# Last tile of a transformer layer with two layer norms: the first 256 columns are normalised by Pool instead of ScalarE

## The chip, the cores and the metric

The kernel runs as one program on all 8 cores of one Trainium2 chip. Each core works on one batch row of the input (2048 positions of 1024 features) and exchanges nothing with the others. The metric is the device time in microseconds (us) of the slowest core; the times given are medians of several runs.

The engines of a core are called here PE or TensorE (matmuls), DVE or VectorE, ACT or ScalarE, POOL or Pool (GpSimd) and SP (SyncE, which here only issues DMAs). An engine's name with a q behind it (SPq, ACTq) is its sequencer, which among other things issues DMAs.

## The reference

One attention block and one linear block, each with a residual and a layer norm behind it:

```python
# attention
q = x @ w_q.T + b_q ; k = x @ w_k.T + b_k ; v = x @ w_v.T + b_v
k_full = concat([k_0, k]) ; v_full = concat([v_0, v])      # one sink position
out = softmax(q @ k_full.T) @ v_full
x1 = layernorm(x + (x + out))
# feed-forward with a low-rank addition
W_eff = W + up_aux @ (lora_up @ (lora_down @ down_aux))
x2 = layernorm(x1 + (x1 @ W_eff.T + b))                    # the output
```

`layernorm` subtracts the mean of a row's 1024 features and divides by the root of their variance plus 1e-5. The change touches only the division and subtraction of the second layer norm, for one tile.

## The kernel before, in words

The 2048 positions of a core are 16 tiles (`NT`) of 128 rows by 1024 float32 columns. A tile lives in one of eight ring buffers (`RING`); tile 15, the last, is in `RING[7]`. Each engine has its own instruction list, written out by hand; an engine executes its list in order, and engines wait for each other on semaphores (`wait_ge`, `then_inc`).

The first 60 us or so make the projections. Then a loop over the 16 tiles runs the scores, the softmax, the product with the values (matmuls of line 460), the first layer norm, the feed-forward product (line 473, and line 490 for the last tile), the residual, and the second layer norm. Stores of finished tiles are issued by SP in tile order.

The second layer norm of tiles 0 to 12 is done by ScalarE (`rstd2`, `shift2`, `norm2`): a squared sum (line 771), the logarithm (775), the reciprocal root `R2` (778), the shift `NM2` = -mean times root (783), and the normalising activation over 1024 columns (801). Tiles 13 and 14 get their root from ScalarE too, but Pool normalises them (line 962) from `MN2`, the negated mean, and `R2`.

The last tile is handled on its own, since nothing comes behind it that could hide it. `ffn_end` on TensorE makes it in four quarters of 256 columns. `z_end` on DVE adds each quarter to the residual (626) and takes its statistics (629), joins them (631, `MV2`: mean and variance), and writes the negated mean `MN2` (633). `shift_end` on ScalarE makes the root `R2` (790, 793) and then the shift `NM2` (783). Once the root is there, the 1024 columns are normalised by two engines at a time: DVE takes columns 512 to 1023 and then 256 to 511 (two instructions of line 637), ScalarE takes columns 0 to 255 (line 801). Three DMAs store them: SP issues the two pieces of DVE (line 246, 256 KB and 128 KB), ScalarE's own queue issues its piece (line 854, 128 KB). At the end SP waits until every store has landed (line 249), and the program is over.

Semaphores of that place: `v_ag2` (mean and variance joined), `v_mn2` (negated mean), `a_ln2` and `a_r2` (logarithm and root), `a_n2` (shift), `a_out` (a tile normalised by ScalarE), `g_out` (by Pool), `v_out` (a piece by DVE), `q_out` (a store landed).

Of the kernel before, what the change touches and what calls it, by code (L numbers as in the profile page):

```python
# [9 lines left out]
AF = mybir.ActivationFunctionType  # L10

S = 2048
D = 1024
NT = 16
# [3 lines left out]
NS = 8  # L18
# [24 lines left out]
def build_nc():  # L43
# [21 lines left out]
    def at(name, cols, dt, off):  # L65
        return nc.alloc_sbuf_tensor_at(name, [128, cols], dt, offset=off)

    def region(nbytes):
        off = top[0]
        top[0] += (nbytes + 31) // 32 * 32  # L70
        return off
# [13 lines left out]
    RING = [at(f"ring{i}", D, F32, o_pt + 16384 + i * 4096) for i in range(NS)]  # L85
# [48 lines left out]
    MN2 = at("MN2", 16, F32, region(64))  # L134
# [7 lines left out]
    def bank(b, n=1):  # L142
# [30 lines left out]
    a_lora, a_ln1, a_r1, a_n1, a_x1b, a_ln2, a_r2, a_n2, a_out = (  # L173
        sem(n) for n in ("a_lora", "a_ln1", "a_r1", "a_n1", "a_x1b", "a_ln2", "a_r2", "a_n2",
                         "a_out"))
    v_mn1, v_mn2, v_out, g_out = (sem(n) for n in ("v_mn1", "v_mn2", "v_out", "g_out"))
# [3 lines left out]
    with nc.Block() as blk:  # L180
# [526 lines left out]
        def _(ac):  # L707
# [73 lines left out]
            def shift2(i):  # L781
                ac.wait_ge(a_r2, i + 1)
                ac.activation(NM2[:, i:i + 1], MN2[:, i:i + 1], AF.Copy,
                              scale=R2[:, i:i + 1]).then_inc(a_n2, 1)

            def shift_end():

                i = NT - 1
                ac.wait_ge(v_ag2, 1)
                ac.activation(LN2[:, i:i + 1], MV2[:, 1:2], AF.Ln,  # L790
                              bias=EPSC[:, 1:2], scale=1.0).then_inc(a_ln2, 1)
                ac.wait_ge(a_ln2, i + 1)
                ac.activation(R2[:, i:i + 1], LN2[:, i:i + 1], AF.Exp,
                              scale=-0.5).then_inc(a_r2, 1)
                ac.wait_ge(v_mn2, i + 1)
                shift2(i)

            def norm2(i):
                ac.wait_ge(a_n2, i + 1 if i < NT - 1 else NT - 2)
                w = D if i < NT - 1 else 256  # L800
                ac.activation(RING[i % NS][:, 0:w], RING[i % NS][:, 0:w], AF.Identity,  # L801
                              bias=NM2[:, i:i + 1], scale=R2[:, i:i + 1]).then_inc(a_out, 1)

            ac.wait_ge(q_xp[0], 16)
# [32 lines left out]
            for i in range(2, NT):  # L837
                if 3 <= i < NT - 1:
                    rstd2(i - 3)
                    shift2(i - 3)  # L840
                    norm2(i - 3)
                if i + 2 < NT:
                    pexp(i + 2)
                rstd1(i)
                x1b(i)
            rstd2(NT - 4)
            shift2(NT - 4)
            norm2(NT - 4)
            for i in range(NT - 3, NT - 1):
                rstd2(i)  # L850
            shift_end()
            norm2(NT - 1)
            ac.wait_ge(a_out, NT - 2)
            ac.dma_start(out_d[(NT - 1) * 128:NT * 128, 0:256],
                         RING[NS - 1][:, 0:256]).then_inc(q_out[NS - 1], 16)

# [1 line left out]
        def _(g):  # L858
# [97 lines left out]
            add_bias(NT - 1)  # L956


            for i in range(NT - 3, NT - 1):
                g.wait_ge(v_mn2, i + 1)  # L960
                g.wait_ge(a_r2, i + 1)
                g.tensor_scalar(RING[i % NS][:, :], RING[i % NS][:, :], MN2[:, i:i + 1],
                                R2[:, i:i + 1], OP.add, OP.mult).then_inc(g_out, 1)

    return nc
# [83 lines left out]
```

## Time and profile before

| what | us |
|---|---|
| three runs, median | 272.06 |
| three runs, lowest and highest | 271.89, 272.71 |
| the profiled execution, its own time | 272.39 |
| its span on the slowest core (core 3), first to last instruction | 270.2 |
| spans of the eight cores | 268.9 to 270.2 |
| TensorE busy in the span | 260.1 (96%) |
| Pool busy | 189.9 (70%) |
| DVE busy | 169.6 (63%) |
| ScalarE busy | 157.9 (58%) |

The span is what the trace covers, and 2.2 us of the profiled execution lie around it. TensorE has work nearly all the time: its last matmul begins before 264.5 us, and what follows, some 6 us, is the tail in which the last tile is normalised and stored. The shares of busy time tell nothing of this tail; it is read from the order of the last instructions and from the DMA queues.

### The profile page before, as it was taken

The numbers are of one execution on the slowest core, as the hardware profiler recorded it, in microseconds if no ns is written. First come the engines' busy times: TensorE is split into PE (matmuls) and PEld (weight loads), VectorE is DVE, ScalarE is ACT, GpSimd is POOL, SyncE is SP. The second block draws the span as 40 slices with busy tenths as digits, with TensorE's granted clock in tenths as the row PEclk, the third lists the DMA queues.
The fourth block names the chain that finished last, engine by engine and source line by source line (L and its number), as shares of the span: only waits on it lengthen the run. The fifth ranks groups of instructions, "written<-read, shape, count | busy, mean of one in ns | idle before, by whom it ended". The sixth has DMA issues, their size and how long they took to land.

```text
span 270.2 us, 4318 instructions; the slowest of 8 cores (268.9 to 270.2 us)
## 1 busy us (share of the span) xinstructions
PE 260.1 (96%) x1270; PEld 117.6 (44%) x1270; DVE 169.6 (63%) x296; ACT 157.9 (58%) x269; POOL 189.9 (70%) x134
## 2 busy tenths in 40 slices
PE   7699999999999999999999999999999999999991
PEld 2244444434444444444444444444444444444460
DVE  0470427336898678297786876858768577622454
ACT  3370000761424357388888787787877878764672
POOL 7980000277793707999999999979797797978551
PEclk9999999999999999999999999999999999999998
DMA  6999999899969926625598587585975936441145
GB/s 152 147 166 162 172 153 178 189 244 175 119 120 314 224 42 116 119 41 155 136 178 233 145 164 192 112 208 147 167 189 113 206 116 116 124 110 45 35 143 207
DMA packets 61270, 41.06 MB, mean 152 GB/s; under 512 B 52010, under 2 KB 52266, under 8 KB 61248
## 3 DMA queue, kind: packets, MB, share of 16 engines
q1 hardware_dynamic: 55504, 30.81, 47.9%
q0 software_dynamic: 5600, 9.86, 23.9%
q8 instruction: 10, 0.16, 0.2%
q10 hardware_dynamic: 144, 0.13, 0.1%
q14 instruction: 12, 0.10, 0.1%
HBM read 28.62 MB, written 8.39 MB: 137 GB/s over the span
## 4 chain that ended last, share of the span: by engine, by line
PE 92%; DMA 3%; DVE 2%; issue 1%; ACT 1%; DVEq 0%; SPq 0%; ACTq 0%
PE PB L460 41%; PE PB L290 20%; PE PB L473 19%; PE PB L427 5%; PE PB L280 3%; DMA stg<-wvP 3%; PE PB L282 3%; DVE PB L562 1%; PE PB L370 1%; PE PB L441 1%; DVE ST L629 0%; DVEq L628 0%; DVE ring L626 0%; DVE ring L609 0%; DVE WV L642 0%
## 5 line engine op out<-in xcount | busy, mean ns | idle before, releaser
L460 PE MATMUL PB<-VH,pt 128*128 128x512 bf16 x512 | 113.0, 379 | 0.0
L460 PEld LDWEIGHTS PB<-VH,pt 128*128 128x128 bf16 x512 | 50.0, 98 | 60.5 <-issue 0.3
L290 PE MATMUL PB<-WV,XT 128*128 128x512 bf16 x256 | 56.4, 379 | 2.3 <-DVE WV L642 2.1
L473 PE MATMUL PB<-WEFF,x1t 128*128 128x512 bf16 x240 | 53.9, 379 | 0.0
L589 DVE SCALAR_TENSOR_TENSOR ring<-PB,RLH,ring 128x512 f32<-128x512 f32 x32 | 23.8, 751 | 28.4 <-PE PB L460 17.0
L742 ACT ACTIVATE p<-PB,NM 128x2048 bf16<-128x2048 f32 x16 | 31.4, 1965 | 16.1 <-DVE NM L573 16.1
L914 POOL TENSOR_TENSOR ring<-ring,VT 128x1024 f32<-128x1024 f32 x16 | 37.7, 2354 | 3.3 <-POOL VT L910 3.3
L934 POOL TENSOR_TENSOR ring<-ring,BB 128x1024 f32<-128x1024 f32 x16 | 37.7, 2355 | 2.4
L290 PEld LDWEIGHTS PB<-WV,XT 128*128 128x128 bf16 x256 | 24.7, 98 | 32.7 <-issue 3.6
L562 DVE SCALAR_TENSOR_TENSOR PB<-KB,QC,PB 128x2048 f32<-128x2048 bf16 x16 | 37.6, 2348 | 0.6 <-PE PB L427 0.5
L901 POOL TENSOR_TENSOR ring<-ring,BVB 128x1024 f32<-128x1024 f32 x16 | 37.6, 2355 | 0.0
L569 DVE TENSOR_REDUCE M<-PB 128x1 f32<-128x2048 f32 x16 | 36.6, 2291 | 1.1
L473 PEld LDWEIGHTS PB<-WEFF,x1t 128*128 128x128 bf16 x240 | 23.5, 98 | 28.3
L931 POOL TENSOR_SCALAR ring<-ring,R,NM 128x1024 f32<-128x1024 f32 x16 | 19.2, 1197 | 22.3 <-ACT x1b L766 22.3
L751 ACT ACTIVATE x1b<-ring,MN 128x1024 bf16<-128x1024 f32 x16 | 18.4, 1149 | 23.3 <-DVE MN L596 23.3
L609 DVE SCALAR_TENSOR_TENSOR ring<-PB,ring 128x512 f32<-128x512 f32 x30 | 20.6, 692 | 17.5 <-PE PB L473 17.5
L897 POOL DMA_DIRECT2D WEFF<-WT x8 | 7.1, 1046 | 34.7 <-ACT WEFF L735 31.9
L766 ACT ACTIVATE x1b<-ring,NM,R 128x1024 bf16<-128x1024 f32 x16 | 19.8, 1240 | 1.7 <-ACT NM L761 0.4
L910 POOL TENSOR_SCALAR VT<-V0B,PS,RLH 128x1024 f32<-128x1024 f32 x16 | 19.2, 1198 | 0.0
L771 ACT ACTIVATE SQ<-ring,MN 128x1024 bf16<-128x1024 f32 x15 | 17.0, 1134 | 1.2 <-DVE MN L616 1.2
L556 DVE TENSOR_TENSOR VH<-PB,spl 128x512 bf16<-128x512 f32 x18 | 11.6, 686 | 9.7 <-PE PB L290 9.5
L801 ACT ACTIVATE ring<-ring,NM,R 128x1024 f32<-128x1024 f32 (+1 forms) x14 | 16.7, 1196 | 1.3
(86 smaller groups left out, 219.8 us busy)
## 6 DMA issues: line engine op xcount, KB each, us to landing
out<-ring SPq DMA_DIRECT2D x15, 512.0 KB, 2.9
ring<-x SPq DMA_DIRECT2D x14, 512.0 KB, 5.3
XT<-xP POOLq DMA_DIRECT2D x15, 256.0 KB, 23.2
WEFF<-WT POOLq DMA_DIRECT2D x8, 256.0 KB, 12.0
WV<-wvP POOLq DMA_DIRECT2D x7, 256.0 KB, 17.5
ring<-x POOLq DMA_DIRECT2D x2, 512.0 KB, 36.0
WQK<-wqkP POOLq DMA_DIRECT2D x2, 288.0 KB, 27.1
stg<-xP SPq DMA_DIRECT2D x1, 512.0 KB, 4.5
```

Source lines behind the costliest of these rows:

```text
L290: return te.matmul(bank(b), XT[:, o:o + 128], WV[:, (n * ND + c) * 512:(n * ND + c + 1) * 512], start=(c == first), stop=(c == last))
L460: ins = te.matmul(bank(4 + n), PT[i % 4][:, c * 128:(c + 1) * 128], VH[:, c * D + n * 512:c * D + (n + 1) * 512], start=(c == 0), stop=(c ...
L473: ins = te.matmul(bank(6 + n), X1T[i % 4][:, c * 128:(c + 1) * 128], WEFF[:, c * D + n * 512:c * D + (n + 1) * 512], start=(c == 0), stop= ...
L562: ve.scalar_tensor_tensor(bank(0, 4), KB[:, :], QC[:, j:j + 1], bank(0, 4), OP.mult, OP.add)
L569: ve.reduce_max(M2[:, 2 * j:2 * j + 1], bank(0, 4), axis=AX)
L589: ve.scalar_tensor_tensor(RING[i % NS][:, sl], bank(4 + n), RLH[:, i:i + 1], RING[i % NS][:, sl], OP.mult, OP.add, accum_out=SY[:, 2 * i + ...
L609: ve.scalar_tensor_tensor(RING[i % NS][:, sl], bank(6 + n), 1.0, RING[i % NS][:, sl], OP.mult, OP.add, accum_out=SZ[:, 2 * i + n:2 * i + n ...
L742: ac.activation(P[j % 2][:, :], bank(0, 4), AF.Exp, bias=NM[:, j:j + 1], scale=1.0, accum_out=LACC[:, j:j + 1]).then_inc(a_exp, 1)
L766: ac.activation(X1B[i % 2][:, :], RING[i % NS][:, :], AF.Identity, bias=NM1[:, i:i + 1], scale=R1[:, i:i + 1]).then_inc(a_x1b, 1)
L901: g.tensor_tensor(RING[i % NS][:, :], RING[i % NS][:, :], BVB[:, :], OP.add).then_inc(g_xb, 1)
L914: g.tensor_tensor(RING[i % NS][:, :], RING[i % NS][:, :], VT[:, :], OP.add).then_inc(g_xs, 1)
L934: g.tensor_tensor(RING[i % NS][:, :], RING[i % NS][:, :], BB[:, :], OP.add).then_inc(g_yb, 1)
```

## The change

For the last tile, columns 0 to 255 are no longer normalised by ScalarE but by Pool, as the third turn of the loop that already normalises tiles 13 and 14 there. Pool waits for the negated mean and the root and writes (x + `MN2`) * `R2`, 256 columns wide. ScalarE no longer makes the shift `NM2` of the last tile, and no longer waits for `v_mn2` there. The store of these columns stays in ScalarE's queue, and now waits for `g_out`, which is Pool's third piece. `norm2` loses its special case. DVE's two pieces and their stores by SP are as before.

```diff
@@ shift_end, norm2 (ScalarE)
                 ac.activation(R2[:, i:i + 1], LN2[:, i:i + 1], AF.Exp,
                               scale=-0.5).then_inc(a_r2, 1)
-                ac.wait_ge(v_mn2, i + 1)
-                shift2(i)
-
             def norm2(i):
-                ac.wait_ge(a_n2, i + 1 if i < NT - 1 else NT - 2)
-                w = D if i < NT - 1 else 256
-                ac.activation(RING[i % NS][:, 0:w], RING[i % NS][:, 0:w], AF.Identity,
+                ac.wait_ge(a_n2, i + 1)
+                ac.activation(RING[i % NS][:, :], RING[i % NS][:, :], AF.Identity,
                               bias=NM2[:, i:i + 1], scale=R2[:, i:i + 1]).then_inc(a_out, 1)
@@ end of ScalarE's list
             shift_end()
-            norm2(NT - 1)
-            ac.wait_ge(a_out, NT - 2)
+            ac.wait_ge(g_out, 3)
             ac.dma_start(out_d[(NT - 1) * 128:NT * 128, 0:256],
                          RING[NS - 1][:, 0:256]).then_inc(q_out[NS - 1], 16)
@@ end of Pool's list
-            for i in range(NT - 3, NT - 1):
+            for i in range(NT - 3, NT):
+                w = 256 if i == NT - 1 else D
                 g.wait_ge(v_mn2, i + 1)
                 g.wait_ge(a_r2, i + 1)
-                g.tensor_scalar(RING[i % NS][:, :], RING[i % NS][:, :], MN2[:, i:i + 1],
+                g.tensor_scalar(RING[i % NS][:, 0:w], RING[i % NS][:, 0:w], MN2[:, i:i + 1],
                                 R2[:, i:i + 1], OP.add, OP.mult).then_inc(g_out, 1)
```

The end of ScalarE's list before, from the logarithm of tile 14 on. The names are those of the program, with a buffer number behind them; `ring_63` is the last tile's buffer.

```order
L775 ACTIVATE LN_136<-VS_129,EPSC 128x1 [waits a_sq2]
L778 ACTIVATE R_137<-LN_136 128x1 [waits a_ln2]
L790 ACTIVATE LN_136<-MV_134,EPSC 128x1 [waits v_ag2]
L793 ACTIVATE R_137<-LN_136 128x1 [waits a_ln2]
L783 ACTIVATE NM_138<-MN_135,R_137 128x1 [waits v_mn2,a_r2]
L801 ACTIVATE ring_63<-ring_63,NM_138,R_137 128x256 [waits a_n2]
L854 DMA out<-ring_63 128x256 [waits a_out]
```

The same place of ScalarE's list in the changed kernel.

```order
L775 ACTIVATE LN_136<-VS_129,EPSC 128x1 [waits a_sq2]
L778 ACTIVATE R_137<-LN_136 128x1 [waits a_ln2]
L790 ACTIVATE LN_136<-MV_134,EPSC 128x1 [waits v_ag2]
L793 ACTIVATE R_137<-LN_136 128x1 [waits a_ln2]
L849 DMA out<-ring_63 128x256 [waits g_out]
```

Two activations are gone, and the DMA stands right behind the root, with a wait for Pool.

The end of Pool's list before.

```order
L931 TENSOR_SCALAR ring_63<-ring_63,R_132,NM_133 128x1024 [waits a_x1b]
L934 TENSOR_TENSOR ring_63<-ring_63,BB 128x1024 [waits g_x1]
L962 TENSOR_SCALAR ring_61<-ring_61,MN_135,R_137 128x1024 [waits v_mn2,a_r2]
L962 TENSOR_SCALAR ring_62<-ring_62,MN_135,R_137 128x1024 [waits v_mn2,a_r2]
L180 UNCONDITIONAL_BRANCH
```

The same place of Pool's list in the changed kernel.

```order
L926 TENSOR_SCALAR ring_63<-ring_63,R_132,NM_133 128x1024 [waits a_x1b]
L929 TENSOR_TENSOR ring_63<-ring_63,BB 128x1024 [waits g_x1]
L958 TENSOR_SCALAR ring_61<-ring_61,MN_135,R_137 128x1024 [waits v_mn2,a_r2]
L958 TENSOR_SCALAR ring_62<-ring_62,MN_135,R_137 128x1024 [waits v_mn2,a_r2]
L958 TENSOR_SCALAR ring_63<-ring_63,MN_135,R_137 128x256 [waits v_mn2,a_r2]
L180 UNCONDITIONAL_BRANCH
```

One instruction of 256 columns is added at the very end. The lists of TensorE, DVE and SP are the same in both kernels.

## Rows read from the trace of the kernel before

**Rows 1.** The slowest core: span, and mean granted clock of TensorE
```profile
core 3: 270.2 us, clock 0.995
```

**Rows 2.** Chain that ended last, in time: start us, us, what
```profile
266.24 0.21 ACT R L793
...
266.53 0.30 ACT NM L783
...
266.92 0.60 ACT ring L801
```

**Rows 3.** Timeline of the tail: start us, us, engine, line, operation
```profile
266.55 0.87 DVE L637 TENSOR_SCALAR ring<-ring,MV,R 128x512 f32<-128x512 f32 x2 [0.54 <-ACT R L793]
...
267.16 0.33 SPq L246 DMA_DIRECT2D out<-ring  x1
...
267.59 0.38 SPq L246 DMA_DIRECT2D out<-ring  x1
267.60 0.39 ACTq L854 DMA_DIRECT2D out<-ring  x1
```

**Rows 4.** DMA issues, 265 to 268 us: KB, median us from issue to landing
```profile
out<-ring SPq DMA_DIRECT2D x1, 256.0 KB, 2.1
out<-ring SPq DMA_DIRECT2D x1, 128.0 KB, 2.2
out<-ring ACTq DMA_DIRECT2D x1, 128.0 KB, 2.4
```

**Rows 5.** SP's last line: ns of one, first and last start us
```profile
L249 SPq EVENT_SEMAPHORE  x8: 17/17/17, 268.0 to 270.0; - x8
```

**Rows 6.** Stretches of the tail; the last three columns: TensorE clock, DMA share, GB/s
```profile
267.90:268.00 0.10, 0.00 (x0) 0.00 (x0) 0.00 (x0) 0.00 (x0) 0.00 (x0) 0.50 0.21 82
...
268.00:269.50 1.50, 0.00 (x0) 0.00 (x0) 0.00 (x0) 0.00 (x0) 0.00 (x0) 0.50 0.95 339
...
269.50:269.60 0.10, 0.00 (x0) 0.00 (x0) 0.00 (x0) 0.00 (x0) 0.00 (x0) 0.50 0.22 72
```

**Rows 7.** DMA queues, 268.8 to 268.9, then 268.9 to 269.0: packets, MB, share
```profile
q1 hardware_dynamic: 35, 0.03, 91.0%
...
q10 hardware_dynamic: 11, 0.01, 31.6%
```

**Rows 8.** Pool's groups by shape: busy us, mean ns, idle before
```profile
L914 POOL TENSOR_TENSOR ring<-ring,VT 128x1024 f32<-128x1024 f32 x16 | 37.7, 2354 | 3.3 <-POOL VT L910 3.3
...
L931 POOL TENSOR_SCALAR ring<-ring,R,NM 128x1024 f32<-128x1024 f32 x16 | 19.2, 1197 | 22.3 <-ACT x1b L766 22.3
...
L926 POOL TENSOR_TENSOR VH<-vtmp,spl 128x512 bf16<-128x512 f32 x6 | 7.5, 1266 | 6.5 <-ACT vtmp L731 6.5
...
L941 POOL TENSOR_SCALAR BVB<-BVB 128x1024 f32<-128x1024 f32 x1 | 2.8, 2786 | 0.5 <-POOL V0B L939 0.5
```

**Rows 9.** Timeline where Pool normalises tiles 13 and 14: start us, us
```profile
260.59 0.20 ACT L778 ACTIVATE R<-LN 128x1 f32<-128x1 f32 x1
...
260.97 1.20 POOL L962 TENSOR_SCALAR ring<-ring,MN,R 128x1024 f32<-128x1024 f32 x1 [1.65 <-ACT R L778]
...
264.13 1.19 POOL L962 TENSOR_SCALAR ring<-ring,MN,R 128x1024 f32<-128x1024 f32 x1 [1.97 <-ACT R L778]
```

**Rows 10.** DVE's groups by shape: busy us, mean ns, idle before
```profile
L637 DVE TENSOR_SCALAR ring<-ring,MV,R 128x512 f32<-128x512 f32 x1 | 0.5, 545 | 0.5 <-ACT R L793 0.5
...
L637 DVE TENSOR_SCALAR ring<-ring,MV,R 128x256 f32<-128x256 f32 x1 | 0.4, 407 | 0.0
```

**Rows 11.** Timeline of the start, Pool and DVE: start us, us
```profile
8.08 0.65 POOL L865 DMA_DIRECT2D WV<-wvP  x1
8.60 0.83 POOL L862 DMA_DIRECT2D XT<-xP  x1
...
9.41 1.08 POOL L862 DMA_DIRECT2D XT<-xP  x2
...
8.61 0.69 DVE L642 CAST WV<-stg 128x1024 bf16<-128x1024 f32 x1 [6.87 <-DMA stg<-wvP]
```

## The prediction, made before the changed kernel had run

> **What bounds the kernel now.** The cores come first: the time is that of the slowest, core 3, with a span of 270.2 us [rows 1]; the others lie down to 268.9. Their spans differ by more than anything the change can move, but the tail is alike on each, so what it gains or loses on one it does on all. Then the chain of waits: TensorE holds it nearly to the end, and nothing that the change touches comes before the last matmul. Its last links are all on ScalarE: the root (written at 266.45), the shift, the normalising of 256 columns, which ends at 267.52 [rows 2]. Beside it DVE normalises its 768 columns from 266.55 to 267.42 [rows 3].
>
> The chain view stops at the last compute instruction, so the rest is read from the stores. SP issues 256 KB at 267.16 and 128 KB at 267.59, ScalarE's queue issues 128 KB at 267.60 [rows 3]. They land 2.1, 2.2 and 2.4 us later [rows 4], thus at 269.3, 269.8 and 270.0. The last is ScalarE's, and SP's final wait is over at 270.0 [rows 5], 0.2 us ahead of the end of the span.
>
> Why do 128 KB take as long as 256 KB? The 16 DMA engines answer: they begin at about 267.95, are busy to 95% from 268.0 to 269.5 at 339 GB/s, and run dry by 269.6 [rows 6]. Three stores of 512 KB together are served there without a gap, and ScalarE's queue (q10) sends its first packets only after 268.9, while SP's (q1) had the engines nearly to itself up to there [rows 7]. So the end is made of three terms: the first store's issue at 267.16 plus 0.8 us to its packets, 1.6 us in which 512 KB drain, and 0.4 us from the last packet to the landing. 267.16 + 0.8 + 1.6 + 0.4 = 270.0. ScalarE's piece is in this sum only if its packets are ready too late to fill the drain.
>
> **The change part by part.** Removed from ScalarE: the shift (0.30 us) and the 256-column activation (0.60 us), with a gap of 0.08 us in front of each: from the root at 266.45 to 267.52 it is 1.07 us. ScalarE's wait for the negated mean goes with them; the shift began 0.08 us after the root, the gap that every step here has, so the mean was there already and the wait is worth nothing.
>
> Added on Pool, the start: for tile 13 Pool begins 0.18 us after the root is written (260.79 to 260.97) [rows 9]. Here that gives 266.45 + 0.18 = 266.63. Pool is through with tile 14 at 264.13 + 1.19 = 265.32 [rows 9], so no queue stands in front.
>
> Added on Pool, the duration: the same operation over 1024 columns takes 1.20 us [rows 8]. No row has it at 256. Scaled by columns it is 0.30 us, and this is the low end, since it leaves no fixed part. For the fixed part the nearest rows are the two-input operation at 1024 and 512 columns, 2354 and 1266 ns [rows 8]: 1088 ns for 512 columns, so 178 ns are fixed. With that, 256 columns take 0.178 + (1.197 - 0.178) / 4 = 0.43 us. The high end is half of the 512-column row, 0.63 us. I take 0.43, since both of its parts come from Pool's own rows; an estimate.
>
> Added, the neighbour: Pool would run just while DVE runs its two instructions. These cost 545 and 407 ns for 512 and 256 columns [rows 10], so 138 ns for 256 columns more, 0.54 ns a column. The trace has one more place where DVE is as fast as that from SBUF to SBUF: a cast of 1024 columns in 0.69 us at 8.61, at most 0.68 ns a column. Pool was issuing DMAs then, one each 0.52 us; the one that began at 8.60 held up the next until 9.41, which is 0.81 us later and 0.1 us behind DVE's end at 9.30 [rows 11]. One row, but it speaks for Pool standing still while DVE goes at that rate. DVE starts at 266.55, 0.08 us before Pool would. So I take it that Pool gets its turn only after DVE's second instruction at 267.42: end at 267.42 + 0.43 = 267.85, with the ends 267.72 and 268.05. If Pool isn't held up, it ends at 266.63 + 0.43 = 267.06.
>
> The Trainium skill, page "SBUF — State Buffer", section "Who interferes with whom", has the rule behind that row: DVE in a two-port mode and GpSimd share a port pair, whoever issues first has it for its whole instruction, and the other waits. By that rule the late end is the one to take.
>
> The store: ScalarE's queue issues 0.08 us behind what it waits for (267.52 to 267.60), and its issue costs the same as before. Issue at 267.93 (267.80 to 268.13) in the late case, 267.14 in the early one, against 267.60 before. What does being 0.33 us later cost? The packets need between 0.8 us (SP's first store) and 1.35 us (q10: 267.60 to 268.95) to begin, 128 KB at 339 GB/s take 0.39 us, and the landing is 0.4 us behind. From 267.93 that is 269.5 to 270.1, against 270.0 before: the engines are busy with SP's 384 KB until 267.95 + 1.2 = 269.15, and the store's 0.39 us follows these or fits between. So the cost of being late lies between nothing and 0.1 us, and with the high end of Pool's duration at 0.3 us. SP's 128 KB, on the other hand, has less company and may land a little before 269.8. I take no change for the late case: the drain of 512 KB from the same start, with the same tail, sets the end.
>
> In the early case ScalarE's 128 KB are issued at 267.14, which is 0.02 us before SP's first store. The drain begins 0.02 us sooner and still has 512 KB. The end moves by 0.02 us, not by the 0.46 us that the issue has gained.
>
> Pool's new instruction has nothing queued behind it, and ScalarE's new wait for Pool has only the DMA behind it. TensorE, DVE and SP have the same lists. All that comes before 266.4 us is as before.
>
> **Sum.** The profiled execution: 272.39 us, span 270.2, 2.2 around it. Change -1.07 + 1.40 (the piece) on ScalarE's path, 0.0 at the end. The profiled run is 0.3 us above the median of 272.06, so against the median the forecast is 272.06 + 0.0, say 272.1 us.
>
> **The rivals.**
>
> *A. The paths of the instructions count, not the drain, and Pool runs at once.* Then each store keeps its own time to landing. ScalarE's lands at 267.14 + 2.4 = 269.5, and the last is SP's second at 269.8: a gain of 0.2 us, 271.8 us. For it: the chain as the profile draws it. Against: engines at 95% for 1.5 us, and rows 11.
>
> *B. The paths count, and Pool is held up.* ScalarE's store is issued at 267.93 and takes 2.4 us again: 270.3, a loss of 0.3 us, 272.4 us (by the ends of Pool's duration, 0.2 to 0.5 us). A variant of it: Pool gets in between DVE's two instructions at 267.10, runs to 267.53, DVE's second then ends at 267.94 and SP's second store is issued at 268.01 and lands at 270.2, also 0.2 us late. For it: 1.35 us from issue to the first packet on q10 may be that queue's own cost and not the others' work. The rule of the Trainium skill's page "SBUF — State Buffer", taken with the chain alone, ends here.
>
> *C. Slower beyond the measurement: Pool's instruction is dear.* The line 941 is a one-input operation of 1024 columns as well and takes 2.79 us, 1.59 us more than line 931 [rows 8]; if the last one carried such a surcharge and is held up by DVE, Pool ends at 267.85 + 1.59 = 269.44 and the store, issued at 269.52, lands 1.6 to 2.15 us later, 271.1 to 271.7: a loss of 1.1 to 1.7 us, 273.2 to 273.8. It decides from the point at which the issue is later than 268.4 (from there even the short time to landing, 0.8 + 0.39 + 0.4, ends after 270.0), and it exceeds what a measurement can tell from an issue at 268.7 to 269.2 on. Against it: line 962 has the very form of the new instruction and took 1.20 us on tile 13.
>
> *D. Nothing reaches the slowest core's time,* since cores differ by up to 1.3 us for reasons ahead of the tail: the same time as the forecast.
>
> **How the numbers follow.** The forecast, with D: 0.60. A: 0.14. B: 0.22. C: 0.04. A measurement of this kernel can tell about 0.3%, 0.8 us, from no change. The forecast, A and B all lie inside that; only C and the scatter of the medians themselves lie outside. That gives faster by over 0.3% 0.02, within 0.3% 0.94, slower by over 0.3% 0.04. The range has to hold A to B, 271.8 to 272.4, and to this comes the scatter of the runs of one kernel, 271.89 to 272.71 in three, which a median of a few runs feels by perhaps 0.3 us on either side: 271.5 to 272.8. C stays out.
>
> **What the profile after would show.** Right: the last three stores still keep the DMA engines at 0.9 or more from about 268.0 to 269.5, SP's final wait ends 3.5 to 3.7 us after the root is written (270.0 - 266.45 = 3.55 before), and Pool's new instruction ends 0.3 us or more after DVE's second. If Pool ends 0.6 us after the root instead, the step on the neighbour was wrong and the end should still not move by more than 0.1 us; if it moves by 0.2 us, A is right and the drain doesn't bind. If q10's first packets come 1.35 us after its issue again and the DMA engines stand idle before them, B is right. A prediction of no change fails if Pool's instruction lasts over 0.9 us after DVE's end, or if anything ahead of 266.4 us differs.

## The result, and the profile after

| | before | changed | note |
|---|---|---|---|
| median, us | 272.27 | 273.0 | 22 runs each, taken together |
| ratio | | 1.0025 | 95% interval 1.0014 to 1.0036 |
| span of the slowest core, profiled | 270.2 (core 3) | 271.5 (core 1) | |

The changed kernel is slower by 0.7 us (0.0025 x 272.27). The forecast was no change, 272.1, with a range up to 272.8. The median lies 0.2 us above that range, and the loss is clear of zero. One of the changed kernel's 22 runs, at 278.82 us, had four cores in a state with a lower clock, and the ratio leaves it out.

The spans of two different cores can't be compared: what comes ahead of the tail makes them differ by more than the loss. The moment from which the change can act is the end of the root (line 793, 266.45 us in [rows 2], 266.92 on core 1 after the change). All that follows is counted from it.

The timeline of the tail of the changed kernel, core 1 (start us, us, engine, line, operation), answers to [rows 3]:

```profile
266.72 0.20 ACT L793 ACTIVATE R<-LN 128x1 f32<-128x1 f32 x1
...
267.04 1.04 DVE L637 TENSOR_SCALAR ring<-ring,MV,R 128x512 f32<-128x512 f32 x2 [0.55 <-ACT R L793]
267.10 0.83 POOL L958 TENSOR_SCALAR ring<-ring,MN,R 128x256 f32<-128x256 f32 x1 [1.30 <-ACT R L793]
...
267.65 0.33 SPq L246 DMA_DIRECT2D out<-ring  x1
...
268.00 0.41 ACTq L849 DMA_DIRECT2D out<-ring  x1
...
268.14 0.33 SPq L246 DMA_DIRECT2D out<-ring  x1
```

Pool begins 0.18 us after the root, as for tile 13, and ends 1.01 us after it (267.93). ScalarE's queue issues at 1.08 instead of 1.15 us after the root, SP's second store at 1.22 instead of 1.14. So the piece is ready a little sooner than before, and another one a little later. The same instructions by shape (busy us, mean ns) show what that is:

```profile
L958 POOL TENSOR_SCALAR ring<-ring,MN,R 128x256 f32<-128x256 f32 x1 | 0.8, 826 | 1.3 <-ACT R L793 1.3
L637 DVE TENSOR_SCALAR ring<-ring,MV,R 128x256 f32<-128x256 f32 x1 | 0.6, 576 | 0.0
L637 DVE TENSOR_SCALAR ring<-ring,MV,R 128x512 f32<-128x512 f32 x1 | 0.5, 547 | 0.5 <-ACT R L793 0.5
```

DVE's first piece took what it took before, its second 576 instead of 407 ns [rows 10]. Now the stores: landings, SP's final wait, and the DMA engines in stretches (columns as in [rows 6]):

```profile
out<-ring SPq DMA_DIRECT2D x1, 256.0 KB, 2.1
out<-ring ACTq DMA_DIRECT2D x1, 128.0 KB, 2.2
out<-ring SPq DMA_DIRECT2D x1, 128.0 KB, 2.3
```

```profile
L249 SPq EVENT_SEMAPHORE  x8: 17/17/17, 268.5 to 270.5; - x8
```

```profile
268.40:268.50 0.10, 0.00 (x0) 0.00 (x0) 0.00 (x0) 0.00 (x0) 0.00 (x0) 1.00 0.21 82
268.50:270.00 1.50, 0.00 (x0) 0.00 (x0) 0.00 (x0) 0.00 (x0) 0.00 (x0) 0.97 0.97 339
270.00:270.10 0.10, 0.00 (x0) 0.00 (x0) 0.00 (x0) 0.00 (x0) 0.00 (x0) 0.50 0.21 72
```

The same picture as in [rows 6], 0.5 us later, as the root is (266.92 against 266.45): 339 GB/s without a gap, and SP's wait ends 3.6 us after the root (270.5 - 266.92), against 3.55 before. Counted from the root, all of the output has landed as early as before. But the span goes on for 1.0 us behind that wait; before it was 0.2 us. What waits there is told by the view of waits on SP's sequencer (in total, times, longest), first of the kernel before, from 266 us on:

```profile
SPq L249 <- DMA out<-ring: 1.6, 1, 1.6
SPq L245 <- DVE ring L637: 1.4, 1, 1.4
SPq L180 <- PEq L180: 0.2, 1, 0.2
```

and of the changed kernel:

```profile
SPq L249 <- DMA out<-ring: 1.6, 1, 1.6
SPq L245 <- DVE ring L637: 1.4, 1, 1.4
SPq L180 <- PEq L180: 0.9, 1, 0.9
```

Line 180 is the end of the block, where the engines meet: each drains (waits until its own work is done) and then signals the others. The view names PEq as what ended SP's wait, but its rows per engine say who was late (ns of one, first and last start us; PEldq is TensorE's sequencer), before, core 3:

```profile
L180 POOLq EVENT_SEMAPHORE  x2: 17/17/17, 270.1 to 270.1; - x2
L180 PEldq DRAIN  x1: 2155/2155/2155, 262.2 to 262.2; - x1
L180 POOLq DRAIN  x1: 4592/4592/4592, 264.1 to 264.1; - x1
L180 DVEq DRAIN  x1: 844/844/844, 266.6 to 266.6; - x1
L180 ACTq DRAIN  x1: 112/112/112, 268.0 to 268.0; - x1
L180 SPq DRAIN  x1: 7/7/7, 270.0 to 270.0; - x1
L180 SPq EVENT_SEMAPHORE  x1: 17/17/17, 270.2 to 270.2; - x1
```

and after, core 1:

```profile
L180 POOLq EVENT_SEMAPHORE  x2: 17/17/17, 271.3 to 271.4; - x2
L180 PEldq DRAIN  x1: 2155/2155/2155, 262.7 to 262.7; - x1
L180 POOLq DRAIN  x1: 4224/4224/4224, 267.1 to 267.1; - x1
L180 DVEq DRAIN  x1: 1012/1012/1012, 267.1 to 267.1; - x1
L180 ACTq DRAIN  x1: 112/112/112, 268.4 to 268.4; - x1
L180 SPq DRAIN  x1: 7/7/7, 270.5 to 270.5; - x1
L180 SPq EVENT_SEMAPHORE  x1: 17/17/17, 271.4 to 271.4; - x1
```

Pool's drain begins as soon as its last instruction has been handed out. Before, it ended at 264.1 + 4.6 = 268.7, which is 3.4 us after Pool's last instruction (265.32) and 1.3 us ahead of SP. After, it ends at 267.1 + 4.2 = 271.3, again 3.4 us after Pool's last instruction (267.93), but now 0.8 us behind SP. TensorE, DVE and ScalarE are through by 264.9, 268.1 and 268.5. So Pool ends the program. The change put 256 columns on the one engine that takes 3.4 us to finish.

Neither the list of busy groups nor the chain of waits shows this, since a drain is not busy time. The chain of the changed kernel ends on DVE's drain of the same line, an engine that was through 3 us before.

### The profile page after: what moved, and what is told of

It is laid out like the page before. It is cut to its first block, busy times and chain, and to the rows that moved or that the text cites. A ratio compares the mean times of both kernels' runs of the same rounds, so it can differ in the third digit from the quotient of the medians.

```text
span 271.5 us, 4316 instructions; the slowest of 8 cores (269.6 to 271.5 us)
## 1 busy us (share of the span) xinstructions
PE 261.3 (96%) x1270; PEld 117.9 (43%) x1270; DVE 169.7 (63%) x296; ACT 157.5 (58%) x267; POOL 190.7 (70%) x135
## 3 DMA queue, kind: packets, MB, share of 16 engines
q0 software_dynamic: 5600, 9.86, 24.1%
## 4 chain that ended last, share of the span: by engine, by line
PE 91%; DMA 3%; DVE 3%; DVEq 1%; issue 1%; ACT 0%; SPq 0%; ACTq 0%
PE PB L460 41%; PE PB L290 20%; PE PB L473 19%; PE PB L427 5%; PE PB L280 3%; DMA stg<-wvP 3%; PE PB L282 3%; DVE PB L562 1%; PE PB L370 1%; PE PB L441 1%; DVE ST L629 0%; DVEq L628 0%; DVE ring L626 0%; DVE WV L642 0%; DVE ring L609 0%
## 5 line engine op out<-in xcount | busy, mean ns | idle before, releaser
L290 PE MATMUL PB<-WV,XT 128*128 128x512 bf16 x256 | 56.4, 379 | 1.6 <-DVE WV L642 1.4
L609 DVE SCALAR_TENSOR_TENSOR ring<-PB,ring 128x512 f32<-128x512 f32 x30 | 20.6, 692 | 17.5 <-PE PB L473 17.5
L797 ACT ACTIVATE ring<-ring,NM,R 128x1024 f32<-128x1024 f32 x13 | 16.2, 1243 | 1.2
```

The lines of the kernel that those rows point to most:

```text
L290: return te.matmul(bank(b), XT[:, o:o + 128], WV[:, (n * ND + c) * 512:(n * ND + c + 1) * 512], start=(c == first), stop=(c == last))
L609: ve.scalar_tensor_tensor(RING[i % NS][:, sl], bank(6 + n), 1.0, RING[i % NS][:, sl], OP.mult, OP.add, accum_out=SZ[:, 2 * i + n:2 * i + n ...
```

## The experiments

**The quantity.** For each kernel five moments were read on each of the eight cores from the timeline, the rows of line 180 and those of SP's final wait, counted from the end of the root; the table has the medians over the cores, in us. The last column is the second less the first, taken core by core. The views give the starts of drains and waits and the spans to 0.1 us, so a difference of 0.05 us between two cells means little.

| kernel | Pool's last instruction ends | Pool's drain ends | SP's final wait ends | span ends | Pool's drain beyond its last instruction |
|---|---|---|---|---|---|
| before | -1.10 | 2.24 | 3.56 | 3.84 | 3.34 |
| changed | 1.00 | 4.38 | 3.58 | 4.57 | 3.38 |
| p_early | -0.46 | 2.86 | 3.59 | 3.88 | 3.32 |
| p_late | 1.20 | 4.55 | 3.60 | 4.80 | 3.35 |
| pool_behind | 1.71 | 5.08 | 3.58 | 5.31 | 3.37 |
| a_drain | 1.00 | 1.06 | 3.56 | 3.83 | 0.06 |
| a_drain_gap | 1.00 | 1.07 | 3.58 | 3.83 | 0.08 |
| a_drain_first | 1.00 | 1.72 | 3.54 | 3.84 | 0.72 |
| small_first | -1.13 | 2.22 | 3.50 | 3.79 | 3.34 |
| dve_all | -1.12 | 2.24 | 3.54 | 3.84 | 3.36 |

**p_late: one tiny instruction on Pool, late.** Is it Pool's drain, or the data that Pool now handles?

```diff
 (kernel before, end of Pool's list)
+            g.wait_ge(v_out, 2)
+            g.memset(WZ[:, 0:1], 0.0)
```

> The kernel before, with one more instruction on Pool: a memset of one column of a tile that nobody reads any more, behind DVE's last instruction. ScalarE keeps its 256 columns, and Pool touches no data of the last tile. Theory (Pool's drain): at the end of the program Pool's sequencer needs 3.4 us behind Pool's last instruction before the engines can meet, and this is now last. The memset ends some 1.25 us after the root, the drain 3.4 us later, the span 0.17 us behind that: 4.8 us after the root against 3.75 before, so +1.0 us, 0.4% slower (ratio 1.004). Rival (the stores, or DVE and Pool in each other's way): nothing of that is changed here, ratio 1.000, and SP's final wait still ends the program.

Ratio 1.0034 (1.0015 to 1.0052). Pool's instruction and its drain, core 1:

```profile
267.50 0.10 POOL L965 MEMSET WZ<- 128x1 bf16 x1 [2.20 <-DVE ring L637]
```

```profile
L180 POOLq DRAIN  x1: 3447/3447/3447, 267.5 to 267.5; - x1
```

An instruction of 0.10 us, which nobody needs, makes the span end 0.96 us later (4.80 against 3.84 after the root). Pool touches no data of the last tile here, its work is tiny and DVE is not in its way, and still the span is longer: what counts is the moment at which Pool has its last instruction.

**p_early: the same instruction ahead of the root.**

```diff
 (kernel before, end of Pool's list)
+            g.wait_ge(v_ag2, 1)
+            g.memset(WZ[:, 0:1], 0.0)
```

> The same memset, but let go by the joined mean and variance, 0.7 us ahead of the root. Theory (Pool's drain): the memset ends some 0.4 us ahead of the root, the drain 3.0 us after it, which is still ahead of SP's final wait at 3.55 us: ratio 1.000. Rival (any instruction more on Pool at the end costs, wherever it stands): as slow as with the late memset, 1.002 to 1.004.

Ratio 1.0005 (0.9988 to 1.0022). The drain ends 2.86 us after the root and is covered by the stores. That speaks against a cost for one Pool instruction more as such. The timing alone wouldn't quite exclude the rival's 1.002, but the span does: 3.88 us after the root, against 3.84 before and 4.80 in p_late.

**pool_behind: Pool's piece out of DVE's way.**

```diff
 (changed kernel, Pool's last turn)
                 g.wait_ge(a_r2, i + 1)
+                if i == NT - 1:
+                    g.wait_ge(v_out, 2)
```

> The changed kernel, in which Pool's 256 columns wait for DVE's second piece too, so the two don't overlap. Theory (Pool's drain): the piece begins 1.1 us after the root and takes the 0.43 us of the estimate, since nothing is in its way; drain ends at 1.55 + 3.4 = 4.95, span 5.1 us after the root against 4.55 in the changed kernel and 3.75 before: 1.3 us over before, ratio 1.005. DVE's two instructions are back at 545 and 407 ns. Rival (the loss comes from DVE and Pool in each other's way, 0.17 us on DVE): DVE's part is given back and the time lies at or below that of the changed kernel, ratio 1.002 or less.

Ratio 1.0055 (1.0039 to 1.0072), slower than the changed kernel, though the two engines no longer meet:

```profile
266.62 0.87 DVE L637 TENSOR_SCALAR ring<-ring,MV,R 128x512 f32<-128x512 f32 x2 [0.54 <-ACT R L793]
...
267.67 0.55 POOL L960 TENSOR_SCALAR ring<-ring,MN,R 128x256 f32<-128x256 f32 x1 [2.26 <-DVE ring L637]
```

DVE is back at 0.87 us for both pieces, Pool alone takes 0.55 us (0.43 had been expected), and SP's final wait ends as always. The span follows Pool: its last instruction is 0.71 us later than in the changed kernel, the span 0.74 us. With the changed kernel and p_late these are three points with one rule: the span ends 3.57 to 3.60 us after Pool's last instruction (4.57 - 1.00, 4.80 - 1.20, 5.31 - 1.71). The rival, a loss through DVE and Pool in each other's way, falls.

**a_drain: is the wait owed once?** Where do 3.4 us come from? At the start of the program Pool's drain behind its first memsets takes 0.17 us (ns, start us):

```profile
L44 POOLq DRAIN  x1: 169/169/169, 0.6 to 0.6; - x1
```

Between that and the end lie 40 DMAs that Pool issued: 32 in the first 19 us and 8 up to 61 us. Between those memsets and 61.4 us it does nothing else.

```diff
 (changed kernel, Pool's list, behind its last DMA issue)
+            g.drain()
```

> The changed kernel with a drain written into Pool's list behind its last DMA issue, at about 60 us, where Pool has idle time. Theory a (the 3.4 us are owed once, for the DMAs that Pool issued before): the early drain takes about 3 us, the one at the end is through when Pool's last instruction is, SP's final wait is last again, ratio 1.000 to before. Theory b (each drain behind Pool's computing costs 3.4 us anew): the final drain is unchanged, 3.4 us behind the last instruction, ratio 1.0025 as in the changed kernel.

Ratio 1.0405 (1.0378 to 1.0432), far from what was expected, and all the same the answer. The drains of lines 894 and 180, core 7:

```profile
L894 POOLq DRAIN  x1: 17916/17916/17916, 59.8 to 59.8; - x1
```

```profile
L180 POOLq DRAIN  x1: 947/947/947, 277.4 to 277.4; - x1
```

The final drain is through 0.06 us after Pool's last instruction, though Pool computed for 200 us between the two. So the 3.4 us are owed for what Pool did up to 61 us, its DMAs, and are paid once. The size and the harm of the early drain were missed: it stood right behind the last loads, which land 15.5 us after their issue, and held Pool for 17.9 us just where the others need it; TensorE (line 460) alone then stands idle for 8.6 us until Pool's line 923 is done.

**a_drain_gap: the same, where Pool has time.** Ahead of tile 15's bias step Pool stands idle for 3.2 us.

```diff
 (changed kernel, Pool's list)
+            g.drain()
             add_bias(NT - 1)
```

> The changed kernel with a drain written into Pool's list ahead of tile 15's bias step (at 252.4 us, ahead of 3.2 us in which Pool waits anyway). If the wait at the end is owed once for the DMAs that Pool issued at the start (40 of them, all landed long before), this drain takes about 3.4 us and delays Pool by 0.2 to 0.3 us where DVE doesn't need it for another 2 us; the final drain is over 0.1 us after Pool's last instruction, SP's final wait is last again at 3.55 us after the root, span 3.75 us after it, ratio 1.000 to the kernel before. If each drain behind Pool's computing costs 3.4 us anew, the final one still ends 3.4 us after the last instruction, ratio 1.0025 or more.

Ratio 1.0002 (0.9991 to 1.0013): the loss is gone, with Pool's piece still in place. The early drain, what lies around it, and the final one, core 2:

```profile
L951 POOLq DRAIN  x1: 5746/5746/5746, 250.2 to 250.2; - x1
```

```profile
250.25 2.36 POOL L929 TENSOR_TENSOR ring<-ring,BB 128x1024 f32<-128x1024 f32 x1
256.15 1.20 POOL L926 TENSOR_SCALAR ring<-ring,R,NM 128x1024 f32<-128x1024 f32 x1 [3.54 <-ACT x1b L766]
```

```profile
L180 POOLq DRAIN  x1: 942/942/942, 266.8 to 266.8; - x1
```

The drain is over at 255.95, 3.34 us after the instruction of 250.25 has ended: the same length as at the end of the kernel before, though all DMAs had landed 180 us earlier. The next instruction begins 0.2 us behind it. The span again ends 3.83 us after the root.

**a_drain_first: by the DMA, or whole?**

```diff
 (changed kernel, Pool's list, ahead of its last eight DMA issues)
+            g.drain()
             for c in range(ND):
```

> The changed kernel with a drain ahead of Pool's last eight DMA issues (the loads that add onto WEFF), so that 32 issues lie before it and 8 behind it. It begins at 19 us, in 32 us of Pool's waiting. If the wait is paid per DMA issued since the last drain, the final drain ends 8/40 of 3.4 us, 0.7 us, after Pool's last instruction, which is ahead of SP's final wait: ratio 1.000. If it is paid whole as soon as any DMA was issued since, it is 3.4 us and the ratio 1.0025.

Ratio 1.0002 (0.9990 to 1.0014). Both drains, core 3:

```profile
L887 POOLq DRAIN  x1: 40896/40896/40896, 14.9 to 14.9; - x1
```

```profile
L180 POOLq DRAIN  x1: 1597/1597/1597, 266.7 to 266.7; - x1
```

With 8 DMAs owed the final drain ends 0.72 us after Pool's last instruction, with none 0.07, with 40 it was 3.34 to 3.38. Taken from these: (3.36 - 0.07) / 40 = 0.082 us a DMA, and 8 x 0.082 + 0.07 = 0.73. So it is not paid whole.

By the number of DMAs, or by what they carry? The durations of the final drain decide, since the changed kernel, a_drain_first and a_drain_gap have the same last instruction on Pool: 4224, 1599 and 943 ns (medians of the cores, which differ by at most 5 ns). The last 8 DMAs account for 656 of 3281 ns, 20.0%. They are 20% of the 40, but 20.6% of the packets (1152 of 5600) and 21.3% of the bytes (2.10 of 9.86 MB) of Pool's queue, which would make it 675 and 699 ns. And it is 82.0 ns for each of the 8, of 256 KB, and on average 82.0 ns for each of the 32 before them, whose sizes go from 0.5 to 512 KB. So it is paid by the DMA.

SP issued some 70 DMAs, through a queue that the profile calls hardware_dynamic, where Pool's is software_dynamic. SP's drain takes 7 ns.

The early drain here took 40.9 us, since the loads land up to 36 us after their issue; it made Pool's next issues start at 56.4 us instead of 50.9, which cost no time that can be measured.

**small_first and dve_all: the stores.** The other term on which the forecast rested.

```diff
 (small_first: kernel before, DVE's pieces; SP's list stores them in the same new order)
-                for sl in (slice(512, 1024), slice(256, 512)):
+                for sl in (slice(256, 512), slice(512, 1024)):
 (dve_all: kernel before; ScalarE's shift and activation are gone, its DMA waits for v_out 3)
-                for sl in (slice(512, 1024), slice(256, 512)):
+                for sl in (slice(512, 1024), slice(256, 512), slice(0, 256)):
```

> The kernel before, with DVE's two pieces in the other order: columns 256 to 511 first, 512 to 1023 behind them, their stores likewise. It tries the drain of the stores, the term on which the prediction's no change rested. If the end is first issue + 0.8 + 1.6 + 0.4 us, the first issue moves from 0.71 to 0.59 us after the root, and SP's final wait ends at 3.43 instead of 3.55 us after it: 0.1 us, ratio 0.9996, to be seen in the profile alone. If each store keeps its own time to landing, the large one is issued at 1.1 us after the root and lands 2.1 to 2.2 us later, ScalarE's still lands at 3.55: no gain in the profile.

> The kernel before, but DVE normalises all three pieces (512, 256, 256 columns) and ScalarE's queue stores the last one behind DVE. Pool's list is that of the kernel before. DVE's third instruction ends at 0.10 + 0.87 + 0.33 = 1.3 us after the root, ScalarE's queue issues at 1.4 us instead of 1.15. If the stores' drain sets the end, SP's final wait still ends 3.55 us after the root (within 0.1); if each store keeps its 2.4 us to landing, at 3.8 us. The span ends 0.17 to 0.2 us behind that wait, since Pool's drain is over by then.

small_first: ratio 1.000 (0.9986 to 1.0014), SP's final wait at 3.50 instead of 3.56 us after the root. The issue of the first store is indeed 0.1 us sooner. The 3.50 us lie halfway between the two forecasts, 3.43 and 3.55, and decide between neither. Its large store lands 2.1 us after its issue and its two small ones after 1.8 and 2.3:

```profile
out<-ring SPq DMA_DIRECT2D x1, 256.0 KB, 2.1
out<-ring SPq DMA_DIRECT2D x1, 128.0 KB, 1.8
out<-ring ACTq DMA_DIRECT2D x1, 128.0 KB, 2.3
```

dve_all (one run, 272.6 us, and its profile): ScalarE's queue issues at 267.82, 1.37 us after the root instead of 1.15, and the store takes 2.1 instead of 2.4 us; SP's final wait ends 3.54 us after the root:

```profile
266.56 1.19 DVE L637 TENSOR_SCALAR ring<-ring,MV,R 128x512 f32<-128x512 f32 x3 [0.54 <-ACT R L793]
...
267.82 0.37 ACTq L851 DMA_DIRECT2D out<-ring  x1
```

A store issued 0.22 us later costs nothing, where 3.8 us had been expected if each store keeps its own time to landing. In pool_behind it is issued 0.64 us later than before, and SP's final wait ends at 3.58. So the drain of the 512 KB sets the landing, as the prediction had it. No kernel here beats the one before by anything that can be measured.

## Why the prediction was wrong, step by step

- **What bounds the kernel now.** Right as far as it went: SP's final wait, at 3.55 us after the root, ended the program, and 0.2 us were left behind it. Those 0.2 us were named and not looked into. They are the engines' meeting at line 180, and one more engine was on its way there: Pool, 1.3 us ahead of being last.
- **The step that failed** stands in the part on Pool: "Pool's new instruction has nothing queued behind it". Behind the last instruction of every engine stands the drain of line 180, and on Pool it lasts 3.4 us after its last instruction. In the kernel before it stood in the trace with 4592 ns, readable without any experiment; that it moves with the last instruction, the runs had to show. In the sum this adds a second path: end of Pool's last instruction + 3.4 + 0.2. With the prediction's own 1.40 us after the root for Pool's piece that would have been 5.0 us against 3.75, a loss of 1.2 us; with the measured 1.00 it is 4.6 us. The profiles show 4.57 against 3.84, 0.73 us, and the timing 0.7. With that path taken away (a_drain_gap), the same change gives a ratio of 1.0002, the "no change" of the forecast.
- **The start of Pool's piece**, 0.18 us after the root: right.
- **Its duration**, 0.43 us as an estimate: alone it took 0.55, within the ends given (0.30 and 0.63). The fixed part is larger than two rows of a two-input operation let one think: by 0.55 and 1.20 us for 256 and 1024 columns it is 0.33 us and not 0.18.
- **The neighbour.** That DVE's fast form and Pool hold each other up was right, the order was wrong. The forecast had Pool behind both of DVE's instructions. Pool got in between: DVE's first ended at 267.59, Pool at 267.93, DVE's second at 268.08, 0.17 us longer than alone. This is the variant named under rival B, but milder: DVE ended 1.16 us after the root, where the variant had 1.49. The Trainium skill, page "SBUF — State Buffer", section "Who interferes with whom", lets the first to issue have the shared ports for its whole instruction. The order seen here, one instruction of DVE, one of Pool, one of DVE, agrees with it. The prediction read it as if it held for both of DVE's instructions together, and so took the late end.
- **The drain of the stores.** Right: 0.97 busy at 339 GB/s, SP's wait at 3.5 to 3.6 us after the root in all ten kernels, with issues of ScalarE's store from 1.08 us (changed) to 1.37 us (dve_all) and later still in pool_behind (268.30, 1.79 us after the root, 3.58 at the end). small_first, with 0.06 us of an expected 0.12, neither bears out nor refutes the first term of the sum.
- **Rivals.** A and B put the loss or gain into the stores, and fell with them. C expected a dear instruction and a late store, with a chance of 0.04; the loss came by another path and the point from which C was to decide, an issue at 268.4, has nothing to do with it. D had nothing of the tail reach the slowest core's time, but the 0.73 us of the tail are there as 0.7. None of the rivals was the true one.
- **The range and chances.** The forecast's cases all ended with the landing of a store. Widening it for scatter didn't make up for a path that was missing. The sign named for the stores came true (3.58 us, within 3.5 to 3.7), and neither condition under which no change was to fail was met, as Pool ended 0.15 us ahead of DVE: all of them looked at Pool's piece and the stores, and none at the end of the block.

## What to carry to other kernels

The program ends when the last engine has drained, not when the last store has landed: before moving work to the end of an engine's list, read how long after that engine's last instruction its drain at the end of the block is over, and add this to the end of the new last instruction. In this kernel Pool owes 0.08 us at its next drain for each DMA that it issued, even if it landed 180 us before. If such an engine must be used in the tail, a drain put into a gap of its own, well after the DMAs have landed, takes that off the end; here it needed a gap of some 3.4 us.

## What had not been expected of the hardware

- Pool's drain lasts 0.06 to 0.08 us beyond its last instruction if no DMA was issued since the drain before, 0.72 us with 8 and 3.32 to 3.38 us with 40: 0.082 us a DMA, the same for 8 of 256 KB as on average for 32 of 0.5 to 512 KB, and no less when they had landed 180 us before (a_drain_gap).
- A drain that comes before they have landed takes longer: 17.9 us with 8 fresh loads behind 32 others, 40.9 us in a_drain_first.
- Pool's one-input operation on 256 columns takes 0.55 us alone and 0.83 us between two of DVE's fast instructions, of which the second takes 0.17 us longer.
- A store of 128 KB took from 1.8 to 2.4 us to land, by what was in flight beside it, while the last landing of the three stayed at 3.5 to 3.6 us after the root.

What the 0.082 us per DMA are spent on, no row shows.
